# The 74-row tile of a graph product, computed with its operands exchanged and moved to ninth place

## The edit

The tile order becomes: row blocks 0 to 7, block 10 (the 74 rows) as the ninth, then blocks 8 and 9. For the 74-row tile, TensorE holds the blocks of A (`b_hi`, `b_lo`, 128 columns each) and streams the tile's own columns: the high and low halves side by side (148 columns) against `b_hi`, and the high half (74) against `b_lo`; in the last two k steps the high half against `b_hi`. That gives the transposed tile, as 11 blocks with two partial sums each. ScalarE copies one partial sum, VectorE adds the other, and TensorE transposes the 11 blocks back, between the third and the fourth k step of the tile that follows; from there on the tile goes the common way. The last tile, in four pieces, is now a full one of 128 rows, and what follows its matmuls (gathers, transposes, the small product, the store) is 128 rows wide. Elsewhere the diff replaces the tile's number by `TILE[m]`.

```diff
-    STORED = 38
     CLOSING = 768
-    PICKS = 80
+    TURN_AT = 2
...
+    SHORT = T - 3
+    TILE = [*range(SHORT), T - 1, *range(SHORT, T - 1)]
+    PAIR = 2 * LAST
+
     def rows(t):
         return 128 if t < T - 1 else LAST
+
+    def raw_at(c):
+        return [0, 1, 2, 6][c // 3] * BANK + c % 3 * PAIR
...
-        at_hi = sb("at_hi", [128, 2, K, 128], f32r)
-        at_lo = sb("at_lo", [128, 2, KW, 128], f32r)
+        at_split = sb("at_split", [128, 2 * K + 2 * KW, 128], f32r)
+        at_hi = at_split[:, 0:2 * K, :].rearrange("p (b k) i -> p b k i", b=2)
+        at_lo = at_split[:, 2 * K:, :].rearrange("p (b k) i -> p b k i", b=2)
...
+        short_raw = a_ring[:, 3, 0:T * LAST].rearrange("p (c i) -> p c i", i=LAST)
+        weight_t = a_ring[:, 3, 0:FINAL * 128]
+        final_t_ps = ps[:, SET:SET + FINAL * 128]
+        rest_t_ps = ps[:, SET + BANK:SET + BANK + FINAL * 128]
+        final_ps = ps[:, SET + 2 * BANK:SET + 2 * BANK + C]
...
+        whole = ps[:, 0:SET].rearrange("p (n w) -> p n w", w=BANK)[:, :, 0:3 * PAIR].rearrange(
+            "p n (c h i) -> p n c h i", c=3, h=2)
+        short_parts = [(short_raw[:, 0:9, :].rearrange("p (n c) i -> p n c i", c=3), whole[:, :, :, 0, :],
+                        whole[:, :, :, 1, :])]
+        for c in range(9, T):
+            p, at = rows(c), raw_at(c)
+            short_parts.append((short_raw[0:p, c, :], ps[0:p, at:at + LAST], ps[0:p, at + LAST:at + PAIR]))
...
+            return [TILE[m]] if m != SHORT else [X, Y]
...
+                sp.dma_start(at_raw[:, m % 2, :, :], adj_t[TILE[m]]).then_inc(at_in[m % 2], 16)
...
+            sp.dma_start(out[0:SHORT * 128, :].rearrange("(t p) c -> p t c", p=128), h[:, 0:SHORT, :]).then_inc(stored, 16)
+            sp.dma_start(out[(T - 1) * 128:N, :], h[0:LAST, T - 1, :]).then_inc(stored, 16)
+            for m in (T - 2, T - 1):
+                t = TILE[m]
+                sp.wait_ge(normed, m + 1)
+                sp.dma_start(out[t * 128:t * 128 + 128, :], h[:, t, :]).then_inc(stored, 16)
...
+                if m == SHORT:
+                    act.wait_ge(raw_done, 1)
+                    for part, high, low in short_parts:
+                        nc.scalar.activation(part, low, ACT.Copy).then_inc(raw_copied, 1)
...
+                nc.scalar.activation(q[0:p, m % QS, :], ps[0:p, b * SET:b * SET + N], ACT.Copy,
+                                     scale=d[0:p, t:t + 1]).then_inc(evacuated, 1)
...
-            with pe.Fori(0, (T - 3) // 2) as i:
+            with pe.Fori(0, (SHORT - 2) // 2) as i:
...
+            def short_products():
+
+                for k in range(K):
+                    if k == 0:
+                        pe.wait_ge(lo_head, SHORT - 1)
+                    if k == HEAD:
+                        pe.wait_ge(lo_tail, SHORT - 1)
+                    for c in range(T):
+                        p, at = rows(c), raw_at(c)
+                        cc = slice(c * 128, c * 128 + p)
+                        new = k == 0 and c % 3 == 0
+                        if k < KW:
+                            both = at_split[:, k:2 * K + k + 1:2 * K, 0:LAST]
+                            nc.tensor.matmul(ps[0:p, at:at + PAIR].rearrange("p (h i) -> p h i", h=2), b_hi[:, k, cc], both,
+                                             start=new, stop=False, skip_group_check=True)
+                            nc.tensor.matmul(ps[0:p, at:at + LAST], b_lo[:, k, cc], at_hi[:, 0, k, 0:LAST],
+                                             start=False, stop=False, skip_group_check=True)
+                        else:
+                            mm = nc.tensor.matmul(ps[0:p, at:at + LAST], b_hi[:, k, cc], at_hi[:, 0, k, 0:LAST],
+                                                  start=False, stop=(k == K - 1), skip_group_check=True)
+                mm.then_inc(raw_done, 1)
+
+            def turn_short():
+
+                pe.wait_ge(raw_summed, 3)
+                for c in range(T):
+                    p = rows(c)
+                    mm = nc.tensor.transpose(ps[0:LAST, c * 128:c * 128 + p], short_raw[0:p, c, :], ident[0:p, 0:p])
+                mm.then_inc(tile_done, 1)
+
+            pe.wait_ge(evacuated, SHORT - 1)
+            short_products()
+
+            pe.wait_ge(evacuated, SHORT)
+            pe.wait_ge(lo_head, SHORT)
+            pe.wait_ge(lo_tail, SHORT)
+            for k in range(K):
+                mm = step(1, 128, k, SET)
+                if k == TURN_AT:
+                    turn_short()
+            mm.then_inc(tile_done, 1)
 
             pe.wait_ge(evacuated, T - 2)
             pe.wait_ge(lo_tail, T - 2)
             for n, (c, cw) in enumerate(LAST_CHUNKS):
                 for k in range(K):
-                    mm = step(0, LAST, k, LAST_BANKS[n] * BANK - c, [(c, cw)])
+                    mm = step(0, 128, k, LAST_BANKS[n] * BANK - c, [(c, cw)])
...
+                    mm = nc.tensor.transpose(result[:, t * 128:t * 128 + 128], source[:, t * 128:t * 128 + 128],
+                                             ident)
...
+            def add_short():
+
+                for n, (part, high, low) in enumerate(short_parts):
+                    dve.wait_ge(raw_copied, 3 if n else 1)
+                    nc.vector.tensor_tensor(part, high, part, ALU.add).then_inc(raw_summed, 1)
...
+            add_short()
...
-                p = 128 if m < T - 1 else PICKS
                 for j in range(TOP):
                     a = j if m < T - 1 else TOP - 1 - j
-                    pool.indirect_dma_start(picked[0:p, m % GS, j, :], None, y_dram if m < T - 1 else y_right_dram,
-                                            bass.IndirectOffsetOnAxis(top_at[0:p, m, a:a + 1], 0)
+                    pool.indirect_dma_start(picked[:, m % GS, j, :], None, y_dram if m < T - 1 else y_right_dram,
+                                            bass.IndirectOffsetOnAxis(top_at[:, m, a:a + 1], 0)
```

More of the change, by code:

```diff
@@ L130, in program @@
         unread = keep[:, 0:PICKED].bitcast(mybir.dt.bfloat16)[:, 0:N]
[L132 to L135, removed]
+        final = a_ring[:, 0, CLOSING + 8:CLOSING + 8 + CUT]
+        closing = a_ring[:, 0, CLOSING:CLOSING + 8 + CUT]
+        rest = a_ring[:, 0, 0:CUT]
+        final_t = a_ring[:, 1, 0:FINAL * 128]
         y_keep = a_ring[:, 2, 0:FINAL * C]
[L137 to L141, removed]
+        parts_up = a_ring[:, 0, BANK:BANK + 2 * C]
+        short_raw = a_ring[:, 3, 0:T * LAST].rearrange("p (c i) -> p c i", i=LAST)
[3 more added lines that the diff above has]
+        final_ps = ps[:, SET + 2 * BANK:SET + 2 * BANK + C]
         y_dram = nc.dram_tensor("y_dram", [N, C], f32, kind="Internal").ap()
@@ L182, in program @@
         plain_ready, parts_scaled = sem("plain_ready"), sem("parts_scaled")
+        raw_done, raw_copied, raw_summed = sem("raw_done"), sem("raw_copied"), sem("raw_summed")
         mixed, h_stats, h_moments = sem("mixed"), sem("h_stats"), sem("h_moments")
         std_ready, rstd_ready, normed, stored = sem("std_ready"), sem("rstd_ready"), sem("normed"), sem("stored")
+        whole = ps[:, 0:SET].rearrange("p (n w) -> p n w", w=BANK)[:, :, 0:3 * PAIR].rearrange(
[5 more added lines that the diff above has]
+            short_parts.append((short_raw[0:p, c, :], ps[0:p, at:at + LAST], ps[0:p, at + LAST:at + PAIR]))
         block = ctx.enter_context(nc.Block())
@@ L192, in diagonal_blocks @@
         def diagonal_blocks(m):
-            return [m] if m < T - 1 else [X, Y]
+            return [TILE[m]] if m != SHORT else [X, Y]
         def arrivals(n):
@@ L245, in load_at @@
                 sp.wait_ge(lo_tail, max(m - 3, 1))
-                sp.dma_start(at_raw[:, m % 2, :, :], adj_t[m]).then_inc(at_in[m % 2], 16)
+                sp.dma_start(at_raw[:, m % 2, :, :], adj_t[TILE[m]]).then_inc(at_in[m % 2], 16)
             def spread(i):
@@ L333, in scaled_blocks @@
             def scaled_blocks(m):
-                return (K - 1) * (m - 2) - (1 if m == T - 1 else 0)
+                return (K - 1) * (m - 2) - (1 if m >= SHORT else 0)
             def scale_blocks(m):
@@ L361, in _ @@
                     act.wait_ge(ranked, m - QS + 1)
-                nc.scalar.activation(q[:, m % QS, :], ps[:, b * SET:b * SET + N], ACT.Copy,
-                                     scale=d[:, m:m + 1]).then_inc(evacuated, 1)
+                p, t = rows(TILE[m]), TILE[m]
+                nc.scalar.activation(q[0:p, m % QS, :], ps[0:p, b * SET:b * SET + N], ACT.Copy,
+                                     scale=d[0:p, t:t + 1]).then_inc(evacuated, 1)
                 if m + 3 < T:
@@ L366, in deviation @@
             def deviation(lo, hi):
-                p = rows(hi - 1)
                 act.wait_ge(h_moments, hi)
-                nc.scalar.activation(std[0:p, lo:hi], mean_var[0:p, lo:hi, 1], ACT.Sqrt, bias=eps[0:p, :]
+                nc.scalar.activation(std[:, lo:hi], mean_var[:, lo:hi, 1], ACT.Sqrt, bias=eps[:, :]
                                      ).then_inc(std_ready, 1)
@@ L374, in _ @@
```

(95 more changed lines are left out.)

## The program it belongs to

```python
def layer(x, adj, theta, W, b):          # N = 1354 nodes, 64 features, float32
    def laplacian(A):
        dinv = 1 / sqrt(sum(A, axis=-1))
        return A * dinv[:, None] * dinv[None, :]
    S = laplacian(adj)
    t = sigmoid(theta)                   # two terms
    S = I + t[0] * S + t[1] * (S @ S)
    S = laplacian(S)
    S = S * (rank of each row's entries < 4)   # the 4 largest of a row are kept
    return layernorm(x + (S @ x) @ W.T + b)    # over the features
```

## The kernel as it stood

| | |
|---|---|
| median of 3 runs | 235.37 us (234.79 to 235.85) |
| profiled execution | 235.04 us, span of the profile 233.2 us |
| granted TensorE clock | 0.996 of full speed |
| busy: matmuls | 227.9 us, 98% of the span, 1145 matmuls |
| busy: weight loads | 190.4 us, 1145 loads |
| busy: VectorE, ScalarE, GpSimd | 163.8, 79.0, 145.4 us |
| indirect gathers of four rows a tile | 40, median 2.5 us from issue to landing |

### One profiled run, no edit

The page is one execution under the profiler, slowest core; times in us unless marked ns, Lnnn a source line. Parts: engine busy times, 40 slices in busy tenths (PEclk is TensorE's granted clock), DMA queues, the critical chain, the costliest instruction groups (busy, mean ns, idle before and its releaser), DMA issues.

```text
span 233.2 us, 3165 instructions
## 1 busy us (share of the span) xinstructions
PE 227.9 (98%) x1145; PEld 190.4 (82%) x1145; DVE 163.8 (70%) x293; ACT 79.0 (34%) x166; POOL 145.4 (62%) x152
## 2 busy tenths in 40 slices
PE   7999999999999999999999999999999999999993
PEld 2788888888888888888888888888888888876792
DVE  2899996427986198970980799599599537349584
ACT  5566765205403922020491081063045022020011
POOL 0036999864891598920177888788779769412350
PEclk9999999999999999999999999999999999999998
DMA  7999999649987369805605104104100100000300
GB/s 241 397 333 335 387 322 370 193 140 304 379 228 259 120 196 326 311 1 161 246 1 152 23 6 146 28 6 139 30 11 0 28 17 0 11 11 5 71 17 9
DMA packets 13631, 34.74 MB, mean 149 GB/s; under 512 B 3981, under 2 KB 7290, under 8 KB 13620
## 3 DMA queue, kind: packets, MB, share of 16 engines
q1 hardware_dynamic: 11620, 32.04, 39.6%
q0 software_dynamic: 1808, 2.37, 4.6%
q10 hardware_dynamic: 192, 0.21, 0.3%
HBM read 33.65 MB, written 0.96 MB: 148 GB/s over the span
## 4 chain that ended last, share of the span: by engine, by line
POOL 31%; issue 14%; ACT 3%; DMA 1%; DVE 1%; POOLq 1%; ACTq 0%; DVEq 0%
POOL keep L886 18%; POOL at_lo L872 4%; POOL at_lo L875 3%; ACT at_hi L350 2%; POOL at_raw L824 2%; POOL at_raw L858 1%; POOL at_hi L825 1%; DMA keep<-y_right_dram,top_at 1%; POOL at_hi L827 1%; ACT at_raw L341 1%; POOL at_raw L862 1%; POOLq L63 0%; POOL at_raw L866 0%; DVE h L795 0%; ACT std L369 0%
## 5 line engine op out<-in xcount | busy, mean ns | idle before, releaser
L470 PE MATMUL ps<-b_hi,at_hi 128*128 128x512 f32 (+4 forms) x336 | 86.2, 361 | 0.0
L470 PE MATMUL ps<-b_lo,at_hi 128*128 128x512 f32 (+5 forms) x280 | 75.0, 362 | 0.0
L470 PE MATMUL ps<-b_hi,at_lo 128*128 128x512 f32 (+5 forms) x280 | 74.8, 361 | 0.0
L470 PEld LDWEIGHTS ps<-b_hi,at_hi 128*128 128x128 f32 (+1 forms) x336 | 57.8, 183 | 10.3
L886 POOL DMA_INDIRECT keep<-y_dram,top_at x40 | 43.2, 1079 | 22.1 <-issue 11.1
L470 PEld LDWEIGHTS ps<-b_lo,at_hi 128*128 128x128 f32 (+1 forms) x280 | 48.2, 183 | 8.5
L470 PEld LDWEIGHTS ps<-b_hi,at_lo 128*128 128x128 f32 (+1 forms) x280 | 48.3, 183 | 8.4
L657 DVE SCALAR_TENSOR_TENSOR keep<-a_ring,row_vec 128x1354 bf16<-128x1354 f32 (+1 forms) x22 | 39.2, 1782 | 17.4 <-DMA row_vec<-vec_dram 12.7
L341 ACT ACTIVATE at_raw<-at_raw,b_scale 128x128 f32<-128x128 f32 x87 | 26.3, 390 | 31.0 <-DMA at_raw<-in_adj_t 31.0
L775 DVE SCALAR_TENSOR_TENSOR h<-keep,coef,h 128x64 f32<-128x64 f32 (+1 forms) x42 | 15.5, 368 | 26.4 <-DMA keep<-y_dram,top_at 24.9
L350 ACT ACTIVATE at_hi<-at_raw 128x768 fp32r<-128x768 f32 x8 | 6.8, 847 | 56.6 <-POOL at_raw L862 43.4
(11 more groups left out here) (125 smaller groups left out, 211.4 us busy)
## 6 DMA issues: line engine op xcount, KB each, us to landing
a_ring<-in_adj SPq DMA_DIRECT2D x26, 677.0 KB, 6.3
at_raw<-in_adj_t SPq DMA_DIRECT2D x8, 768.0 KB, 5.3
row_vec<-vec_dram SPq DMA_DIRECT2D x3, 677.0 KB, 3.9
at_raw<-in_pairs SPq DMA_DIRECT2D x11, 128.0 KB, 6.5
a_ring<-in_adj_tail SPq DMA_DIRECT2D x2, 677.0 KB, 7.8
a_ring<-in_adj SPq DMA_DIRECT2D x3, 338.5 KB, 3.4
at_raw<-in_adj_t SPq DMA_DIRECT2D x12, 64.0 KB, 6.3
keep<-y_dram,top_at POOLq DMA_INDIRECT x40, 2.5
```

Of the source, the lines that this page charges most:

```text
L470: mm = nc.tensor.matmul(ps[0:w, base + c:base + c + cw], left[:, b, k, 0:w], right[:, k, c:c + cw], start=(k == 0 and n == 0), stop=(k == ...
```

## Expected

TensorE's gapless matmuls were taken to set the end. The short tile's 7.4 us, transposes' 0.8, last piece's 1.4 and wider end's 0.3 made 9.9 us more, hence 245.3 us, range 238.0 to 247.5.

## Measured

Slower: a run takes 4.3% more time than it did.

| | before | after |
|---|---|---|
| median of 4 runs | 235.13 us (234.79 to 235.85) | 245.21 us (243.95 to 246.87) |
| profiled execution, span | 233.2 us | 245.0 us |
| granted TensorE clock, mean | 0.996 | 0.992 |

The changed kernel is slower: the ratio is 1.043, 95% interval 1.036 to 1.050.

A forecast was written before the change was run, and what follows sets the result against it.

The forecast's parts named there:

- A matmul would cost 112 ns: Short tile on TensorE: 67 ns between matmuls plus 45 ns extra for loading 128 held columns instead of 74.
- The short tile would take 27.1 us: Short tile on TensorE: 242 matmuls at 112 ns each, 7.4 us more than the 19.7 us before.
- Eleven transposes would add 0.8 us: Transposes back in TensorE's stream, in the tile after the short one: about 0.8 us more.
- The last piece, with 128 held columns, would lose 1.4 us: Last piece of the final tile on TensorE: 32 matmuls, each 45 ns longer, together 1.4 us.
- the wider end 0.3: After the last matmul: wider gathers, transposes and store add 0.3 us.
- All of this would lie on TensorE's path: Whole kernel: the added terms, together 9.9 us, all fall on TensorE, which sets the end.
- If the loads hid behind the streams: Tile after the short one: TensorE waits for VectorE's adds, ending about 3 us later, at 238.5 us.
- In the best case: Short tile: loads hide at 67 ns, adds come early, kernel ends at 232.9 us; chance of faster 0.06.

## Afterwards

### Why the prediction was right, and which of its steps were off

The prediction was 245.3 us, 9.9 above before; 245.2 were measured, 10.1 above. The main cause of the measured outcome: in the exchanged product the weight load, not the streamed columns, sets TensorE's pace. With 128 held columns a matmul came every 0.111 us whether it streamed 148 or 74; with 74 held, every 0.07 us. So the short tile took 26.0 us instead of the 19.8 us of a tile in its old form, though it streamed 40% fewer columns. With the order kept and the operands not exchanged the kernel took 237.3 us, against 245.2 with the exchange and 235.1 to 235.4 before.

- *A matmul would cost 112 ns, since a load of 128 columns lasts 45 ns longer than one of 74.* Right: 111.5 ns. The reasoning had to take a pace seen in the kernel before, 67 ns with 74 columns held and 128 streamed, for one set by the load, though the streamed columns alone come to nearly as much (56 ns at 0.44 ns a column). A run in which ten of the twelve k steps held 74 columns in place of 128, with the streams as they were, settled it: 70 ns for streams of 148 and of 74.
- *The short tile would take 27.1 us.* It took 26.0. The 22 matmuls on the eleventh block hold 74 columns only, and were counted at 112 ns instead of 70.
- *Eleven transposes would add 0.8 us.* They added 1.1, 0.103 us each. They too hold 74 columns, but come slower than the products' 0.07 us; no run shows why.
- *The last piece, with 128 held columns, would lose 1.4 us, and the wider end 0.3.* The last tile took 1.5 us more, the end 0.3 more; with only the order changed and no exchange the whole loss was 2.0 us.
- *All of this would lie on TensorE's path, with nothing hidden.* Right: from its first product to its last TensorE waited nowhere, so each term reached the end.
- *If the loads hid behind the streams, the late adds of the short tile's two partial sums would hold TensorE from 188.5 to 194 us and the kernel would end at 238.5.* The wait is real: with 74 columns held in those ten k steps TensorE stood from 190.4 to 195.5 us. The time of that branch was wrong by nearly 6 us, 244.3 measured in that run: with hidden loads the full last tile would cost nothing more, but the loads weren't hidden and it cost its 1.5 us; the adds ended 1.4 us later than forecast; and after the wait the granted clock was 0.50 for the transposes and the first products, which cost 2.3 us more. With the transposes moved three k steps later as well, the wait went, and the kernel still took 240.9 us, because VectorE then came late at the end.
- *In the best case 16.2 + 0.8 us would replace 19.7, for 232.9 us.* These terms give 232.7 from 235.4. No run came near it, since the loads don't hide.
- *Not foreseen:* the granted clock, which in the profiled execution fell to its lower level right behind the short tile and cost 1.7 us (three k steps in 7.21 us instead of 5.55). Together with 0.8 us of a later start in that execution this is why its span grew by 11.8 us, more than the median's 10.1. That the total came so close is partly luck, as terms offset: without clock and start the measured terms add up to 9.1 us, not 9.9 (tile 6.2, transposes 1.1, last tile 1.5, end 0.3), as the tile was 1.1 us cheaper than forecast, and the clock, which the forecast left out, closed most of the gap.

The Trainium skill, page "TensorE: Matmul & The Clock Gate", section "LDWEIGHTS (loading the stationary operand)", gives a load as its columns divided by 1.2, in ns, whatever the number of rows: 107 ns for 128 columns and 62 for 74. At the full clock the trace agrees within 0.01 us by the time from one load's start to the next, 0.111 and 0.07 (the length recorded for one load is longer, 0.19 and 0.15). At the lower clock the loads came every 0.21 and 0.13 us, and there the measurement decides. The section "Back-to-back issue gap" of that page has about 81 ns per matmul for 128 streamed columns; here it was 0.067 us with 74 held and 0.111 with 128, and the measurement decides.

Left open: what exactly makes the granted clock fall while TensorE is never idle. It fell behind the short tile in the profiled execution, and inside it, for some 38 us, in a run in which the wide matmuls streamed 74 columns instead of 148. Before both falls every matmul streamed 74 columns, most of them behind loads of 128: from 191.1 us on in the one, where the clock fell at about 193.5, and from 171.3 us on in the other, where it fell at about 174.9. That was seen twice, but no run varied it alone, and in two of the four executions of the changed kernel the mean clock stayed at 0.997 or more.

### What to carry to other kernels

Before exchanging operands to stream fewer columns, count the matmuls times the load of their held columns beside the streamed columns: in these runs the larger of the two was the price, and here 220 loads of 128 columns (24.5 us) outweighed a stream that the columns alone put at 11 us (26,048 columns at 0.44 ns, from 0.230 us for a matmul of 512 columns and 0.117 for one of 256 in the kernel before). With 256 columns streamed, 0.117 us, it made no difference whether 74 or 128 were held. The spacing of starts in the timeline of the loads tells which of the two holds, and a block of another width in the same trace is a free control. A tile whose result passes through other engines before it can be ranked also moves the waits of all that ranks after it, so cheaper products need not come back as time: in the run that held 74 columns in ten of twelve k steps the tile was 8.0 us shorter than with 128, and the kernel only 0.9 us.

### What the runs showed of the hardware

- A weight load's pace goes with the clock: 128 columns every 0.111 us at 2.4 GHz (granted clock 1.00) and every 0.21 at 1.2 GHz (0.50), about 2.1 and 2.0 clocks a column.
- The granted clock fell with TensorE busy without a gap. With every matmul of the exchanged product from the second k step on streaming 74 columns, most of them behind loads of 128, it was 1.00 up to 174.9 us and 0.50 from there to 213.1 us. A tile expected at 26 us took 44.
- The recorded starts of matmuls under such loads alternate, 0.15 us behind a matmul of 148 columns and 0.07 behind one of 74, while the loads start every 0.11 us; the loads give the pace, single matmul starts mislead.
- Transposes of float32 blocks with 74 columns held came every 0.103 us at the full clock, products of float32r halves with 74 held every 0.07.
